# Expert and channel-mix matmuls on half of TensorE's rows or columns, the two images' ones side by side

## The diff under test

An up matmul now uses only its image's 64 rows (weights and moving operand), a down matmul writes only its image's 64 columns (64 PSUM partitions). The tables now pair block m of image 0 with block m of image 1 (`mu0.0` with `mu0.4`, `up0.0` with `up0.2`). For such a pair PE first waits for both banks, then issues the two up matmuls; for `mu` the two bfloat16 matmuls with `sel_sb` on all rows follow them. The down matmuls of the two images alternate. ScalarE and VectorE run the same functions; ScalarE's order follows the tables.

```diff
--- before.py
+++ after.py
@@ -62,13 +62,13 @@
     (0, 1, ["in0"]), (1, 2, ["cenm0", "cenm1"]), (2, 1, ["cena0"]), (2, 2, ["varm0", "varm1"]), (2, 1, ["vara0"]),
     (3, 1, ["in1"]), (3, 2, ["route0", "route1"]), (3, 1, ["k0", "v0", "r0"]), (3, 1, ["cena1"]),
     (4, "q0", ["qt0", "qt1"]), (5, "q0", ["qo0", "qo1"]), (6, 1, ["vara1"]), (6, 2, ["one0", "one1"]),
-    (7, 1, ["k1", "v1", "r1"]), (8, 2, ["mu0.0", "mu0.1"]), (9, 2, ["mu0.2", "mu0.3"]), (10, 2, ["mu0.4", "mu0.5"]),
-    (10, 2, ["mu0.6", "mu0.7"]), (11, 2, ["md0"]), (12, 2, ["mu1.0"]), (13, 2, ["mu1.1", "mu1.2"]),
-    (13, 2, ["out0"]), (14, "q0", ["ht"]), (14, 2, ["mu1.3", "mu1.4"]), (14, 2, ["mu1.5"]),
-    (14, 2, ["mu1.6", "mu1.7"]), (14, "q0", ["of"]), (16, 1, ["wo0", "wo1"]), (16, 2, ["md1"]),
+    (7, 1, ["k1", "v1", "r1"]), (8, 2, ["mu0.0", "mu0.4"]), (9, 2, ["mu0.1", "mu0.5"]), (10, 2, ["mu0.2", "mu0.6"]),
+    (10, 2, ["mu0.3", "mu0.7"]), (11, 2, ["md0"]), (12, 2, ["mu1.0", "mu1.4"]), (13, 2, ["mu1.1", "mu1.5"]),
+    (13, 2, ["out0"]), (14, "q0", ["ht"]), (14, 2, ["mu1.2", "mu1.6"]),
+    (14, 2, ["mu1.3", "mu1.7"]), (14, "q0", ["of"]), (16, 1, ["wo0", "wo1"]), (16, 2, ["md1"]),
     (19, 1, ["cenf0", "cenf1"]), (20, 1, ["varf0", "varf1"]), (20, "q1", ["qt0", "qt1"]),
-    (21, "q1", ["qo0", "qo1"]), (21, 2, ["out1"]), (22, 1, ["gate0", "gate1"]), (24, 1, ["up0.0", "up0.1"]),
-    (25, 1, ["up0.2", "up0.3"]), (26, 1, ["up1.0", "up1.1"]), (27, 1, ["up1.2", "up1.3"]), (27, "q1", ["ht"]),
+    (21, "q1", ["qo0", "qo1"]), (21, 2, ["out1"]), (22, 1, ["gate0", "gate1"]), (24, 1, ["up0.0", "up0.2"]),
+    (25, 1, ["up0.1", "up0.3"]), (26, 1, ["up1.0", "up1.2"]), (27, 1, ["up1.1", "up1.3"]), (27, "q1", ["ht"]),
     (29, 1, ["dn0"]), (29, "q1", ["of"]), (29, 1, ["dn1"]),
 ]
 
...
@@ -561,16 +561,23 @@
                                 f"cenf{h}")
                     if name.startswith(f"up{h}"):
 
-                        for use in names:
-                            product(it, 1, use, w(W_UP + int(use[-1])), hn[:, cols(h)])
+                        filled_now = [fill(pe, it, 1, use) for use in names]
+                        for b, use in enumerate(names):
+                            bank, done = filled_now[b]
+                            rows = slice(b * C, (b + 1) * C)
+                            pe.matmul(bank, w(W_UP + int(use[-1]))[rows, :], hn[rows, cols(h)],
+                                      start=True, stop=True).then_inc(done, 1)
                     if name == "gate0":
                         pe.wait_ge(ffn_in_ready.sem, ffn_in_ready.at(run, h + 1))
                         product(it, 1, f"gate{h}", w(W_FR), hn[:, cols(h)])
                     if name == f"dn{h}":
                         bank, done = fill(pe, it, 1, f"dn{h}")
                         pe.wait_ge(hidden_ready.sem, hidden_ready.at(run, 4 * h + 4))
-                        for k in range(4):
-                            mm = pe.matmul(bank, w(W_DN + k), hidden[:, 4 * h + k, :], start=(k == 0), stop=(k == 3))
+                        for m in range(2):
+                            for b in range(2):
+                                half = slice(b * C, (b + 1) * C)
+                                mm = pe.matmul(bank[half, :], w(W_DN + 2 * b + m)[:, half], hidden[:, 4 * h + 2 * b + m, :],
+                                               start=(m == 0), stop=(m == 1))
                         mm.then_inc(done, 1)
 
             def part2(it, names):
@@ -597,18 +604,23 @@
                         mm.then_inc(done, 1)
                     if name.startswith(f"mu{h}"):
 
-                        for use in names:
-                            k = int(use[-1])
-                            bank, done = fill(pe, it, 2, use, f"one{h}")
-                            pe.matmul(bank, w(W_MU + k), nm[:, cols(h)], start=True, stop=False)
-                            pe.matmul(bank, sel_sb[:, k, :], others_t[:, cols(h)], start=False,
+                        filled_now = [fill(pe, it, 2, use) for use in names]
+                        for b, use in enumerate(names):
+                            rows = slice(b * C, (b + 1) * C)
+                            pe.matmul(filled_now[b][0], w(W_MU + int(use[-1]))[rows, :], nm[rows, cols(h)],
+                                      start=True, stop=False)
+                        for b, use in enumerate(names):
+                            bank, done = filled_now[b]
+                            pe.matmul(bank, sel_sb[:, int(use[-1]), :], others_t[:, cols(h)], start=False,
                                       stop=True).then_inc(done, 1)
                     if name == f"md{h}":
-                        bank, done = fill(pe, it, 2, f"md{h}", f"mu{h}.6", f"mu{h}.7")
+                        bank, done = fill(pe, it, 2, f"md{h}", f"mu{h}.3", f"mu{h}.7")
                         pe.matmul(bank, w(W_B2), choice_t[:, cols(h)], start=True, stop=False)
-                        for k in range(2 * BLOCKS):
-                            mm = pe.matmul(bank, w(W_MD + k), moe_hidden[:, k, :], start=False,
-                                           stop=(k == 2 * BLOCKS - 1))
+                        for m in range(BLOCKS):
+                            for b in range(2):
+                                half, k = slice(b * C, (b + 1) * C), BLOCKS * b + m
+                                mm = pe.matmul(bank[half, :], w(W_MD + k)[:, half], moe_hidden[:, k, :], start=False,
+                                               stop=(m == BLOCKS - 1))
                         mm.then_inc(done, 1)
                     if name == f"out{h}":
                         bank, done = fill(pe, it, 2, f"out{h}", f"md{h}")
```

## The program it belongs to

```python
# 1: deformable attention: 1024 queries per image, 8 sampled points each, 4 pixels per point (gather)
sampled = bilinear_sample(feature_map, sampling_points)
h = attention(q, sampled @ W_k.T, sampled @ W_v.T)
# 2: RWKV block; its channel mix is
kk = jnp.square(jax.nn.relu(h2 @ Wk_ffn))              # 64 -> 256
x = x + jax.nn.sigmoid(h2 @ Wr_ffn) * (kk @ Wv_ffn)    # 256 -> 64
# 3: top-1 mixture of 32 experts with 16 hidden units each (512 hidden units in all)
h = jax.nn.relu(einsum('nd,ndh->nh', xf, W1[idx]) + b1[idx])   # 64 -> 16 of the chosen expert
out = jax.nn.relu(einsum('nh,nhd->nd', h, W2[idx]) + b2[idx])  # 16 -> 64
```

## The kernel as it stood

| | |
|---|---|
| median of three runs | 2937.78 us (2935.35 to 2939.81) |
| profiled execution | 2935.76 us, span 2933.7 us |
| PE busy | 2454.5 us (84%) |
| VectorE busy | 2328.1 us (79%) |
| ScalarE busy | 1347.2 us (46%) |
| GpSimd busy | 2117.3 us (72%) |
| chain that ended last | GpSimd's gathers 65%, issue 20%, PE 6%, VectorE 4%, ScalarE 3%, DMA 2% |
| PE, 0 to 2940 us in 40 slices (tenths) | 5589889788888978888897888889788888978787 |
| GpSimd, the same slices | 4777777777777777777777777777777777777500 |
| granted TensorE clock, the same slices | 7799999899999989999998999999899999999999 |

### One profiled run, no edit

The page is one execution under the profiler, slowest core; times in us unless marked ns, Lnnn a source line. Parts: engine busy times, 40 slices in busy tenths (PEclk is TensorE's granted clock), DMA queues, the critical chain, the costliest instruction groups (busy, mean ns, idle before and its releaser), DMA issues.

```text
span 2933.7 us, 33872 instructions
## 1 busy us (share of the span) xinstructions
PE 2454.5 (84%) x10680; PEld 1607.5 (55%) x10680; DVE 2328.1 (79%) x3092; ACT 1347.2 (46%) x2326; POOL 2117.3 (72%) x2052
## 2 busy tenths in 40 slices
PE   5589889788888978888897888889788888978787
PEld 4455555555555555555555555555555555555533
DVE  4878888788888878888887878888788888878641
ACT  2335444453544445354444535444453544444463
POOL 4777777777777777777777777777777777777500
PEclk7799999899999989999998999999899999999999
DMA  4333333334343343434333343433434343333300
GB/s 150 108 118 112 111 117 96 120 108 124 112 119 116 95 121 107 125 111 118 116 95 120 107 125 111 119 117 94 122 108 124 112 116 116 95 109 94 88 0 15
DMA packets 139226, 314.68 MB, mean 107 GB/s; under 512 B 68912, under 2 KB 69296, under 8 KB 134960
## 3 DMA queue, kind: packets, MB, share of 16 engines
q0 software_dynamic: 98304, 268.57, 32.1%
q1 hardware_dynamic: 40880, 45.58, 4.5%
HBM read 305.62 MB, written 8.40 MB: 107 GB/s over the span
## 4 chain that ended last, share of the span: by engine, by line
POOL 65%; issue 20%; PE 6%; DVE 4%; ACT 3%; DMA 2%; POOLq 0%; DVEq 0%; SPq 0%; ACTq 0%
POOL gathered L457 65%; DVE weighed L1044 2%; DMA gathered<-pixels,index 2%; PE points_ps L513 1%; PE work_ps L472 1%; PE work_ps L603 1%; PE work_ps L610 1%; ACT rm L733 1%; ACT rm L735 1%; PE work_ps L486 0%; ACT rs L728 0%; PE work_ps L573 0%; PE work_ps L604 0%; POOLq L452 0%; DMA grid_px<-grid 0%
## 5 line engine op out<-in xcount | busy, mean ns | idle before, releaser
L457 POOL DMA_INDIRECT gathered<-pixels,index x2048 | 2117.1, 1034 | 650.6 <-issue 618.7
L1044 DVE TENSOR_TENSOR weighed<-gathered,mix 128x1024 f32<-128x1024 f32 x512 | 601.3, 1216 | 328.1 <-DMA gathered<-pixels,index 321.1
L513 PE MATMUL points_ps<-c_sb,weighed 128*128 128x128 f32 x4096 | 580.4, 303 | 289.6 <-DVE weighed L1044 289.5
L513 PEld LDWEIGHTS points_ps<-c_sb,weighed 128*128 128x128 f32 x4096 | 530.1, 158 | 400.4 <-DVE weighed L1044 347.5
L707 ACT ACTIVATE sampled_t<-points_ps 128x512 f32<-128x512 f32 x256 | 153.2, 598 | 808.2 <-PE points_ps L513 807.6
L525 PE MATMUL kv_ps<-kv_sb,sampled_t 128*128 128x256 f32 x2048 | 469.7, 383 | 7.8 <-DVE products L1072 7.5
L525 PEld LDWEIGHTS kv_ps<-kv_sb,sampled_t 128*128 128x128 f32 x2048 | 386.0, 191 | 91.1 <-issue 22.8
L603 PE MATMUL work_ps<-nm,w_sb 128*128 128x512 f32 x544 | 286.8, 609 | 28.6 <-DVE xm L1207 27.2
L472 PE MATMUL work_ps<-hn,w_sb 128*128 128x512 f32 x544 | 270.7, 623 | 7.6 <-DVE hn L1096 5.3
L835 ACT ACTIVATE moe_hidden<-work_ps,v_sb 128x512 f32<-128x512 f32 x272 | 186.7, 687 | 154.4 <-PE work_ps L604 154.4
L1079 DVE TENSOR_REDUCE scores<-products 128x128 f32<-128x1024 f32 x128 | 245.7, 1920 | 0.0
(11 more groups left out here) (167 smaller groups left out, 3063.3 us busy)
## 6 DMA issues: line engine op xcount, KB each, us to landing
grid_px<-grid SPq DMA_DIRECT2D x32, 1024.0 KB, 5.4
gathered<-pixels,index POOLq DMA_INDIRECT x2048
out<-rm SPq DMA_DIRECT2D x32, 256.0 KB
w_sb<-weights SPq DMA_DIRECT2D x1, 1984.0 KB, 9.5
moe_hidden<-consts SPq DMA_DIRECT2D x1, 512.0 KB, 10.2
attended<-cls SPq DMA_DIRECT2D x1, 512.0 KB, 11.8
c_sb<-consts SPq DMA_DIRECT2D x1, 192.0 KB, 5.2
w_sb<-weights SPq DMA_DIRECT2D x1, 192.0 KB, 5.1
```

Source lines behind the costliest of these rows:

```text
L457: pool.indirect_dma_start(gathered[:, n % RING, k * PATCH:(k + 1) * PATCH], None, pixels, bass.IndirectOffsetOnAxis(ap=index[:, n // TILES ...
L513: mm = pe.matmul(points_ps[:, j * P:(j + 1) * P], weighed[:, n % 2, at:at + 2 * C], ident, is_transpose=True, start=(q == 0), stop=(q == 3))
L1044: ins = dve.tensor_tensor(to[:, :, :, e, :], g[:, :, e, :, :], wt[:, :, e, :].unsqueeze(3).broadcast_to([P, HEADS // 2, 4, C]), ALU.mult)
```

## Forecast, written ahead of the run

GpSimd's gathers bound the kernel until the last one, then a chain of PE, ScalarE and VectorE. Down products -12.9 us and up products +8 us gave about -5 us: 2933 us, range 2924 to 2949.

## Timing with the edit

The edit hardly moved the run time (+0.34%).

The changed kernel takes 2947.46 us (median of nine runs, 2944.0 to 2949.2), the kernel before 2936.91 us in the same comparison (2934.93 to 2940.88): ratio 1.0034, 95% interval 1.0023 to 1.0044. It is about 10 us slower, where a gain of some 5 us was forecast; the time lies inside the range given, but on the other side.

A forecast was written before the change was run, and what follows sets the result against it.

The forecast's parts named there:

- Where the change acts: Whole kernel: GpSimd sets the pace until the last gather; only the 164 us chain of PE, ScalarE and VectorE behind it counts.
- The down products: Tail: two images' matmuls run together in different columns, halving the time; experts -9.6 us, channel mix -3.3 us.
- The up products: Tail expert pairs: PE waits for both banks, 2.5 to 3.0 us against 2.15; +6 to +12 us, some 8 as part is covered.
- the channel mix's up products: Channel mix in the tail: up blocks are paced by ScalarE and stay as they are, no cost charged.
- The rival named: Tail: half-array matmuls don't overlap, down gives nothing, expert pairs 3.5 us, +20 us, 2958 us; no own chance, slower overall 0.23.

## Looking back

### Why the prediction was wrong

The forecast was 2933 us, a gain of about 5 us; the measured time is 2947.46 us, a loss of about 10 us against 2936.91. The forecast was made of a gain of 12.9 us on the down products and a loss of 8 us on the up products, both behind the last gather.

The main cause of the loss is the up side, which costs 22.6 us there: PE must wait until ScalarE has read both banks before each pair of up products, and TensorE ran part of the time at its lower clock, which alone costs 8.3 us or more.

- **Where the change acts: right.** GpSimd's gathers set the pace until the last of them, and its waits stayed at 0.3 us each. PE lost about 233 us of busy time in all (2454.5 to 2221.8 us) and under the gathers nothing came of it; the whole loss is in the tail, the time from the start of the last gather to the end, which went from 166.5 to 178.6 us.
- **The down products: right, at full clock.** Two images' products in different columns run at the same time; sixteen instructions take 3.6 us in place of 6.9. Changed alone, they shortened the tail by 11.8 us (12.9 forecast) and the kernel to 2921.96 us against 2934.56.
- **The up products: the mechanism right, the term too small.** The forecast charged 8 us for the loss of alternating banks: 2.5 to 3.0 us per pair of expert blocks against 2.15, partly covered. Pairs start 2.90 us apart even at full clock: 1.06 us for the four product instructions, the two selections, then both reads of ScalarE (1.27 us) with PE idle for 1.23 us. That is 0.75 us more per pair, 12 us over sixteen pairs. With the clock mostly back at full speed (the filler, below) 14.3 us of the up side's loss remain, so hardly any of it was covered, and the part that the forecast took for covered had no row behind it. Its own figures, 0.35 to 0.85 us more on each of sixteen pairs, come to 6 to 14 us and not to the 6 to 12 that it gave. With full rows and the same wait the kernel took 2947.1 us against 2935.33, with pairs 3.62 us apart, so the wait costs without any half rows. The forecast also put the channel mix's up products at nothing, as paced by ScalarE. Their stretch went from 10.3 to 13.0 us, since PE waits there for both banks too; in the kernel with the filler it was 11.7 us (2859.86 to 2871.53), so some 1.4 us is the wait and the other 1.3 us go with the clock.
- **The step that failed: every term was priced at full clock.** In the changed kernel TensorE stayed at its lower level (granted 0.50, 1.2 GHz) through the first expert half of the last iteration and part of the stretches before: pairs 4.06 us apart, one expert down product 4.15 us and the channel mix's 6.02 us where 3.6 is the full-clock time. Before, the same half was granted 0.86. With a useless full-width product put into each of PE's waits in the tail, the kernel took 2936.29 us, 0.96 us above its kernel before: 9.6 us less loss than the change had. Its tail is 8.3 us shorter than the changed kernel's; the other 1.3 us are less than the start of the last gather varies by between profiles. Of the 17.1 us between the forecast for the tail (4.9 us less) and what it did (12.2 us more), the clock is thus 8.3 us or more, the wait beyond the 8 us forecast for it 6.3 us or less, the smaller gain of the down products 1.1 us and the new order of the blocks 1.4 us.
- **The rival named, that half-array products don't overlap at all, is not what happened.** They overlap fully: a pair of half-row products took 1.06 us where a single one took 1.05. The 2947 us measured come from the wait and the clock.

Put together, the tail became 12.2 us longer. The down products gave 11.8 us and the new order of the blocks cost 1.4 us (each changed alone), so the up side cost 12.2 + 11.8 - 1.4 = 22.6 us. The filler gave back 8.3 us of it, the clock's part at least; the other 14.3 us are mostly the wait (2.90 us per pair where two single blocks needed 2.15).

Could the wait have been left out? With the half-row products issued one bank at a time the kernel took 2954.54 us against 2934.56; 12.2 us of this are in the tail, and why the gathers before it took longer is open. Each block then took 1.37 us in place of 1.08, best read as the switch between 64-row products and the 128-row selection behind each, and the first expert half of the last iteration stayed at 0.50 although PE showed 19.93 us busy of 21.30. This speaks for the half rows as a cause of the low clock here, and not idle time alone: with full rows and 1.23 us idle in each pair the clock rose after the first pair. It is a tendency and no rule. With the same half-row products but full-width down products it was up by the fourth pair of that half (granted 0.62), in the second half of the last iteration the changed kernel was granted 1.00, and two kernels with the same full-width products there were granted 0.86 and 0.82. The page "TensorE: Matmul & The Clock Gate" of the Trainium skill (Part 1) says: "the default state is throttled, and activity releases the throttle." The filler agrees with it (0.50 to 0.88); the half-row stretch, busy by the profile and at 0.50 all the same, is more than that sentence tells. What in the half-row products makes the difference was not taken apart.

A kernel in which more than two banks serve the up products, so that pairs could alternate, was not tried.

### What to carry to other kernels

Products on half of the array cut PE's time nearly to half if they come next to each other and their banks are free: to 0.52 for sixteen down instructions, to 0.58 for four up instructions (1.13 against 1.95 us). Down products that accumulate into one bank, with the images' columns in turn, gave 12.6 us for nothing. Where the pair needs all the banks there are, it takes away the alternation with the engine that reads them: price the period of bank, product and read, not the product. And ask of a change that makes PE's work lighter what clock the stretch will be granted: in a tail where PE sets the end, less work went slower, and one useless full-width product in each wait brought nearly 10 us back.

### What the runs showed of the hardware

- Two float32 products in different 64-row halves, two instructions each, were done in 1.06 us at full clock, as a single one was (1.05 us), against 1.72 us for two full-width products of 0.86 us; in different 64-column halves sixteen instructions took 3.6 us, against 6.87 us. That a float32 product is two instructions of the same half in a row was no hindrance.
- A block of a 64-row product and a 128-row selection took 0.3 us more at full clock than one of full width (1.37 against 1.08 us), 0.19 us behind the product and 0.10 us behind the selection.
- The granted clock stayed at 0.50 for 21.3 us in which PE showed 19.93 us busy, with half-row products and full selections in turn; with full-row products it rose after the first pair, idle times of over 1 us in each pair notwithstanding. With half-row products and the same idle times it rose before the fourth pair in one kernel and not at all in four pairs in another.
- The start of the last gather varied between the kernels with no wait that explains it: it started between 2761.5 and 2777.9 us in the eight profiles, with GpSimd's waits behind VectorE's weighing at 0.3 us at most in all of them. Tails are therefore compared apart from it.
